# Post-norm decoder layer on one core: low parts of the softmax shifts formed on GpSimd, two distinct parts of q and k turned and the third copied by DMA, all queues reordered

### What is the reference?

```python
def attn(x, Wqkv, q_norm_w, k_norm_w, Wo):            # NH = 16, HD = 32
    q, k, v = jnp.split(x @ Wqkv, 3, axis=-1)
    q, k = rmsnorm(q, q_norm_w), rmsnorm(k, k_norm_w)
    ...                                               # heads, rope on q and k
    scores = jnp.where(mask, einsum('bqhd,bkhd->bhqk', q, k) * scale, -inf)
    o = jnp.einsum('bhqk,bkhd->bqhd', jax.nn.softmax(scores, axis=-1), v)
    return o.reshape(b, s, h) @ Wo

def xattn(q, k, v):                                   # 8 heads over d, no mask
    qk = jnp.einsum('bdm,bdn->bmn', qh, kh) * scale
    return jnp.einsum('bmn,bcn->bcm', softmax(qk), vh)

x = layernorm(x + attn(x, ...))
x = layernorm(x + xattn(x, ctx_2048, ctx_2048))
x = layernorm(x + quant_dequant(x) @ quant_dequant(weight).T)
```

### Which lines change?

- Shifts: VectorE now writes the scaled maxima twice, in f32 (`unit1`, `unit2`) and in f16 (the high part), and no longer forms the low part. GpSimd subtracts (`shift_low`, `self_low`), and the turn of the two parts is a VectorE step of its own (`shift_turn`, `self_turn`) that can stand elsewhere in the order.
- Parts of q and k: only the two distinct parts are written (one ScalarE copy instead of two for each of q and k, `part_high`). Two heads share one 128x128 turn, so `parts_T` makes 16 turns a batch, into two PSUM banks instead of four. `self_stack` still makes four copies, of 64 rows instead of 96. The third row block of `qs` and of `ks` is filled by one DMA each, from SBUF to SBUF (`copy_part`, 32 rows of 4 KB), and the first self scores wait for both.
- The orders of all five queues and the PSUM banks are others, in the filling, the loop and the draining. In the loop `cross_scores_T` 0 and 1 stand at stage 5 and all other `cross_scores_T` and all `probs` at stage 6, where before `cross_scores_T` 0 to 4 and `probs` 0 to 8 stood at stage 5. The largest stage is still 7.

The diff, with the order of SyncE for the loop; the other orders are left out.

```diff
@@ -88,7 +88,7 @@
         y16 = sb("y16", [P, D], F16)
         ropeA, ropeB = sb("ropeA", [P, NH, 2, HH]), sb("ropeB", [P, NH, 2, HH])
         junk = sb("junk", [P, D], BF16)
-        qkn = [sb(f"qkn{i}", [P, NH, 3, HD], F16) for i in range(2)]
+        qkn = [sb(f"qkn{i}", [P, NH // 2, 2, 2, HD], F16) for i in range(2)]
         va = [sb(f"va{i}", [P, NH, HD]) for i in range(2)]
         sums_of = sb("sums_of", [P, KC, HD])
         qs = sb("qs", [SROWS + 2, NH, P], F16)
@@ -112,6 +112,7 @@
         yout = sb("yout", [P, D])
 
         ssq, rms = sb("ssq", [P, 2]), sb("rms", [P, 2])
+        unit1, unit2 = sb("unit1", [P, NH]), sb("unit2", [P, GROUPS, 16])
         nm1, sh1 = sb("nm1", [P, NH]), sb("sh1", [P, 2, NH], F16)
         sh1T = sb("sh1T", [P, 32], F16)
         nm2, sh2 = sb("nm2", [P, GROUPS, 16]), sb("sh2", [P, GROUPS, 2, 16], F16)
@@ -141,6 +142,7 @@
         d_kst = [sem(f"d_kst{g}") for g in range(GROUPS)]
         d_qpair = [sem(f"d_qpair{g}") for g in range(GROUPS)]
         d_kpair = [sem(f"d_kpair{g}") for g in range(GROUPS)]
+        d_copied = [sem(f"d_copied{k}") for k in range(2)]
         d_sh1_stored, d_sh1 = sem("d_sh1_stored"), sem("d_sh1")
         d_sh2_stored = [sem(f"d_sh2_stored{g}") for g in range(GROUPS)]
         d_sh2 = [sem(f"d_sh2_{g}") for g in range(GROUPS)]
@@ -195,65 +197,65 @@
             return out
 
         SP_STEPS = steps("""
-            ld_x:0@0 st_kpair:0@4 ld_kpair:0@4 st_sh1:0@1 ld_sh1:0@1 st_x2:0@2 st_kpl:0@4
-            st_qpl:0@2 ld_qst:0@5 ld_kpair:1@4 ld_qpair:1@4 ld_x2r:0@6 ld_kst:0@5 st_sh2:0@5
-            ld_sh2:0@5 st_qpair:0@2 ld_qst:1@5 ld_cx:0@3 st_sh2:1@5 ld_qpair:0@3 ld_kst:1@5
-            ld_sh2:1@5 st_out:0@7""")
+            ld_x:0@0 ld_qpair:0@4 st_kpair:0@4 st_sh1:0@1 ld_kpair:0@4 ld_qst:1@6 ld_sh1:0@1
+            st_sh2:1@6 ld_kst:1@6 st_sh2:0@5 ld_kpair:1@4 st_x2:0@2 st_kpl:0@4 ld_sh2:1@6
+            ld_qpair:1@4 st_qpl:0@3 copy_part:0@0 copy_part:1@0 ld_kst:0@5 ld_cx:0@3 ld_sh2:0@5
+            ld_qst:0@5 st_qpair:0@2 ld_x2r:0@6 st_out:0@7""")
...
@@ -261,7 +263,7 @@
                   ("self_pv", 0): "pvo", ("proj_o", 0): "wo", ("context_T", 0): "vT",
                  ("quant_T", 0): "xdT"}
         OPENS.update({(name, k): f"{turn}{k}" for name, turn, n in (
-            ("parts_T", "tqk", 4), ("self_scores", "s1m", KC), ("self_scores_T", "s1t", KC), ("ffn", "ffn", NQ))
+            ("parts_T", "tqk", 2), ("self_scores", "s1m", KC), ("self_scores_T", "s1t", KC), ("ffn", "ffn", NQ))
             for k in range(n)})
         OPENS.update({("cross_scores_T", n): f"sc{n}" for n in range(N_SC)})
         OPENS.update({("cross_scores", n): f"mxa{n}" for n in range(N_MX)})
@@ -827,6 +826,10 @@
 
             return banks[BANK[name]]
 
+        def part(k, slot):
+
+            return qkn[k][:, :, :, slot, :].rearrange("p i e d -> p e i d")
+
         def both(n):
 
             low, high = BANK[f"mxa{n}"], BANK[f"mxb{n}"]
@@ -950,6 +953,12 @@
                 sp.dma_start(qst[0:PRODUCTS * XD, GH * g:GH * (g + 1), :],
                              qpl_d[b.idx()].rearrange("(j g d) r n -> g (d r) j n", g=GROUPS, d=XD)[g]).then_inc(d_qst[g], 16)
 
+            def copy_part(b, k):
+                sp.wait_ge(*freed(f"tqk{k}", b))
+                sp.sem_inc(passed_sp, 1)
+                rows = (qs, ks)[k]
+                sp.dma_start(rows[2 * HD:3 * HD], rows[HD * k:HD * (k + 1)]).then_inc(d_copied[k], 16)
+
             def st_sh1(b, _):
                 sp.wait_ge(s_sh1, b.n(1, 1))
                 sp.sem_inc(passed_sp, 1)
@@ -1006,7 +1015,7 @@
             run(sp, SP_FILL, SP_STEPS, SP_DRAIN, {
                 "ld_x": ld_x, "ld_cx": ld_cx, "st_kpl": st_kpl, "ld_kst": ld_kst, "ld_qst": ld_qst,
                 "ld_kpair": ld_kpair, "ld_qpair": ld_qpair, "st_kpair": st_kpair, "st_qpair": st_qpair,
-                "st_sh1": st_sh1, "ld_sh1": ld_sh1, "st_sh2": st_sh2, "ld_sh2": ld_sh2,
+                "copy_part": copy_part, "st_sh1": st_sh1, "ld_sh1": ld_sh1, "st_sh2": st_sh2, "ld_sh2": ld_sh2,
                 "st_x2": st_x2, "st_qpl": st_qpl, "ld_x2r": ld_x2r, "st_out": st_out,
                 "ld_w": ld_w, "ld_consts": ld_consts, "ld_wo": ld_wo, "ld_wf": ld_wf})
             sp.wait_ge(d_out, 16 * BATCH)
@@ -1058,8 +1067,8 @@
 
             def part_low(b, k):
                 pool.wait_ge(s_part_h, b.n(2, k + 1))
-                g_.tensor_tensor(qkn[k][:, :, 2 - k, :], ropeA[:].rearrange("p h a d -> p h (a d)"),
-                                 qkn[k][:, :, 0, :], ALU.subtract).then_inc(s_part_l, 1)
+                g_.tensor_tensor(part(k, 1 - k), ropeA[:].rearrange("p (e i) a d -> p e i (a d)", e=2),
+                                 part(k, k), ALU.subtract).then_inc(s_part_l, 1)
 
             def causal(b, c):
                 pool.wait_ge(*freed(f"s1m{c}", b))
@@ -1080,6 +1089,14 @@
                 else:
                     pool.wait_ge(s_k2, b.n(1, 1))
                     g_.tensor_tensor(kpl[:, 2, :], cx_rest[:], kpl[:, 1, :], ALU.subtract).then_inc(s_k3, 1)
+
+            def shift_low(b, g):
+                pool.wait_ge(s_h2, b.n(GROUPS, g + 1))
+                g_.tensor_tensor(sh2[:, g, 1, :], unit2[:, g, :], sh2[:, g, 0, :], ALU.subtract).then_inc(s_l2, 1)
+
+            def self_low(b, _):
+                pool.wait_ge(s_h1, b.n(1, 1))
+                g_.tensor_tensor(sh1[:, 1, :], unit1[:], sh1[:, 0, :], ALU.subtract).then_inc(s_l1, 1)
 
             def oT_low(b, _):
                 pool.wait_ge(s_oTh, b.n(1, 1))
@@ -1124,7 +1141,7 @@
             run(pool, POOL_FILL, POOL_STEPS, POOL_DRAIN, {
                 "mean_square": mean_square, "layer_rstd": layer_rstd, "rope_sum": rope_sum,
                 "part_low": part_low, "mask": mask, "causal": causal, "context_rest": context_rest,
-                "oT_low": oT_low, "add_cross": add_cross, "cross_scale": cross_scale, "quant_unit": quant_unit, "quant_round": quant_round, "query_low": query_low})
+                "oT_low": oT_low, "shift_low": shift_low, "self_low": self_low, "add_cross": add_cross, "cross_scale": cross_scale, "quant_unit": quant_unit, "quant_round": quant_round, "query_low": query_low})
 
 
         @block.scalar
@@ -1156,10 +1173,9 @@
 
             def part_high(b, k):
                 act.wait_ge(s_rope, b.n(2, k + 1))
-                act.wait_ge(*full(f"tqk{2 * k + 1}", b, -1))
-                src = ropeA[:].rearrange("p h a d -> p h (a d)")
-                a.activation(qkn[k][:, :, 0, :], src, ACT.Copy)
-                a.activation(qkn[k][:, :, 1 + k, :], src, ACT.Copy).then_inc(s_part_h, 1)
+                act.wait_ge(*full(f"tqk{k}", b, -1))
+                a.activation(part(k, k), ropeA[:].rearrange("p (e i) a d -> p e i (a d)", e=2), ACT.Copy)\
+                 .then_inc(s_part_h, 1)
 
             def value(b, _):
                 for point in last_of(
@@ -1173,13 +1189,16 @@
             def self_stack(b, i):
 
                 for point in last_of(
-                        full(f"tqk{i}", b),
+                        full(f"tqk{i // 2}", b),
                         full(f"s1t{2 * (i % 2) + 1}", b, -1),
                 ):
                     act.wait_ge(*point)
-                dst = (qs, ks)[i // 2][0:SROWS, 8 * (i % 2):8 * (i % 2) + 8, :]
-                a.activation(dst, at(f"tqk{i}")[0:SROWS, :].bitcast(F16).rearrange("p (h t) -> p h t", h=8), ACT.Copy)\
-                 .then_inc(bank_free[BANK[f"tqk{i}"]], 1)
+                half_rows = slice(2 * HD * (i % 2), 2 * HD * (i % 2 + 1))
+                dst = (qs, ks)[i // 2][0:2 * HD, 8 * (i % 2):8 * (i % 2) + 8, :]
+                copy = a.activation(dst, at(f"tqk{i // 2}")[half_rows, :].bitcast(F16)
+                                    .rearrange("p (h t) -> p h t", h=8), ACT.Copy)
+                if i % 2:
+                    copy.then_inc(bank_free[BANK[f"tqk{i // 2}"]], 1)
 
             def scores_out(b, c):
                 act.wait_ge(*full(f"s1m{c}", b))
@@ -1323,30 +1342,36 @@
             def cross_max(b, n):
                 dve.wait_ge(mx_full, b.n(N_MX, n + 1))
                 p, c = n // KC, n % KC
+                if n % (PG * KC) == 0:
+                    dve.wait_ge(s_h2, b.n(GROUPS, p // PG + 1 - GROUPS))
                 cols = nm2[:, p // PG, :].rearrange("m (l q c) -> m l q c", l=PG, q=2)[:, p % PG, :, c]
                 v.tensor_reduce(cols, both(n), AX.X, ALU.max, negate=True).then_inc(mx_free, 1)
 
             def cross_shift(b, g):
 
                 dve.wait_ge(mx_free, b.n(N_MX, N_MX // GROUPS * (g + 1)))
+                v.tensor_scalar(unit2[:, g, :], nm2[:, g, :], 1.0 / SHIFT_UNIT, None, ALU.mult)
                 v.tensor_scalar(sh2[:, g, 0, :], nm2[:, g, :], 1.0 / SHIFT_UNIT, None, ALU.mult).then_inc(s_h2, 1)
-                dve.wait_ge(s_h2, b.n(GROUPS, g + 1))
-                v.scalar_tensor_tensor(sh2[:, g, 1, :], nm2[:, g, :], 1.0 / SHIFT_UNIT, sh2[:, g, 0, :],
```

(119 more changed lines are left out.)

863 lines of the change are left out of this document (392 added, 471 removed), and 9 rows, old and new, of the table BANK.

### Where does the old version spend its time?

The page is one execution under the profiler, slowest core; times in us unless marked ns, Lnnn a source line. Parts: engine busy times, 40 slices in busy tenths (PEclk is TensorE's granted clock), DMA queues, the critical chain, the costliest instruction groups (busy, mean ns, idle before and its releaser), DMA issues.

```text
span 2873.7 us, 77579 instructions
## 1 busy us (share of the span) xinstructions
PE 2675.4 (93%) x20775; PEld 1347.1 (47%) x20775; DVE 2582.6 (90%) x4042; ACT 2244.6 (78%) x4039; POOL 1611.4 (56%) x2257
## 2 busy tenths in 40 slices
PE   5789999999999999999999999999999999999986
PEld 4554444445444444444444544444444444454321
DVE  7578999999999999999999999999999999998995
ACT  4457788888888888888888888888888888887765
POOL 3444655655655655555565665565555556555533
PEclk8799999999999999999999999999999999999998
DMA  2233544454444445445445444444544544543561
GB/s 92 83 121 100 172 148 136 137 155 141 143 143 143 147 135 154 142 140 151 136 138 153 143 139 146 143 145 136 151 146 138 151 137 139 153 143 109 161 186 46
DMA packets 382348, 396.92 MB, mean 138 GB/s; under 512 B 84417, under 2 KB 313793, under 8 KB 382145
## 3 DMA queue, kind: packets, MB, share of 16 engines
q1 hardware_dynamic: 382144, 394.95, 45.5%
HBM read 208.68 MB, written 186.12 MB: 137 GB/s over the span
## 4 chain that ended last, share of the span: by engine, by line
PE 45%; DVE 24%; issue 11%; SPq 10%; DMA 7%; POOL 1%; ACT 1%; DVEq 0%; POOLq 0%; ACTq 0%
PE psum L1647 10%; DVE nm L1327 10%; PE psum L1632 8%; PE psum L1488 7%; DMA xb<-x 6%; PE psum L1618 5%; PE psum L1481 3%; SPq L929 3%; PE psum L1542 3%; DVE sh L1334 2%; SPq L980 2%; DVE sh L1348 2%; PE psum L1663 2%; PE psum L1584 2%; PE psum L1664 2%
## 5 line engine op out<-in xcount | busy, mean ns | idle before, releaser
L1144 ACT ACTIVATE pp<-psum 128x512 f32<-128x512 f32 x2048 | 1146.5, 602 | 329.4 <-PE psum L1632 283.7
L1327 DVE TENSOR_REDUCE nm<-psum 128x2 f32<-128x1024 f32 x1024 | 1214.0, 1211 | 29.5 <-PE psum L1618 26.0
L1632 PE MATMUL psum<-qst,kst 98*128 98x512 f16 x2048 | 679.7, 386 | 13.3 <-DVE nm L1327 6.7
L1647 PE MATMUL psum<-pp,vT 128*17 128x512 f32 x4096 | 507.5, 597 | 0.4 <-ACT pp L1144 0.3
L1618 PE MATMUL psum<-kpair,qpair 64*128 64x512 bf16 x2048 | 361.9, 385 | 46.2 <-DVE nm L1327 36.2
L1488 PE MATMUL psum<-w_h,xT_h 128*128 128x512 f32 x768 | 387.0, 504 | 9.5 <-DVE xT_l L1356 6.0
L1067 POOL TENSOR_SCALAR_AFFINE_SELECT sm<-sm 128x512 f32<-128x512 f32 x256 | 163.0, 637 | 369.1 <-ACT sm L1187 368.9
L1632 PEld LDWEIGHTS psum<-qst,kst 98*128 98x128 bf16 x2048 | 169.2, 97 | 387.1 <-issue 232.1
L1488 PE MATMUL psum<-w_h,xT_l 128*128 128x512 f32 x768 | 307.7, 401 | 0.0
L1488 PE MATMUL psum<-w_l,xT_h 128*128 128x512 f32 x768 | 307.6, 401 | 0.0
L1618 PEld LDWEIGHTS psum<-kpair,qpair 64*128 64x128 f16 x2048 | 82.8, 93 | 385.3 <-issue 203.8
(11 more groups left out here) (152 smaller groups left out, 5100.8 us busy)
## 6 DMA issues: line engine op xcount, KB each, us to landing
qst<-q_rows SPq DMA_DIRECT2D x128, 320.0 KB, 3.7
kst<-k_rows SPq DMA_DIRECT2D x128, 320.0 KB, 3.6
kpair<-k_pair_rows SPq DMA_DIRECT2D x256, 128.0 KB, 3.0
qpair<-q_pair_rows SPq DMA_DIRECT2D x256, 128.0 KB, 2.9
k_rows<-kpl SPq DMA_DIRECT2D x64, 384.0 KB, 2.4
q_rows<-qpl SPq DMA_DIRECT2D x64, 384.0 KB, 2.6
k_pair_rows<-kpl SPq DMA_DIRECT2D x64, 384.0 KB, 2.6
q_pair_rows<-qpl SPq DMA_DIRECT2D x64, 384.0 KB, 2.7
```

The costliest lines, as they stand in the source:

```text
L1144: a.activation(pp[:, unit % 3, j, :], at(f"sc{n}"), ACT.Exp, scale=CROSS_SCALE).then_inc(st_free, 1)
L1327: v.tensor_reduce(cols, both(n), AX.X, ALU.max, negate=True).then_inc(mx_free, 1)
L1632: t.matmul(at(f"sc{n}"), kst[:, h, i * P:(i + 1) * P], qst[:, h, :], start=True, stop=True).then_inc(st_full, 1)
L1647: last = t.matmul(at(f"pv{g}")[32 * j:32 * j + XD + 1, :], vT[b.i][:, i, GROUPS * j + g, :], pp[:, unit % 3, j, :], start=(i == 0), stop=( ...
```

### How long did it take before?

| what | value |
|---|---|
| time, median of 3 runs | 2878.4 us (2870.08 to 2878.76) |
| the profiled execution: time, span of its core | 2875.41 us, 2873.7 us |
| PE busy (TensorE matmul) | 2675.4 us, 93% |
| PEld busy (TensorE weight load) | 1347.1 us, 47% |
| DVE busy (VectorE) | 2582.6 us, 90% |
| ACT busy (ScalarE) | 2244.6 us, 78% |
| POOL busy (GpSimd) | 1611.4 us, 56% |
| chain that ended last, by engine | PE 45%, DVE 24%, issue 11%, SPq 10%, DMA 7%, POOL 1%, ACT 1% |

### What happened to the run time?

Faster: a run takes 2.3% less time than it did.

The changed kernel takes 2808.72 us (median of 4 runs, 2808.42 to 2811.5) against 2876.15 us for the kernel before in the same comparison: a ratio of 0.9769, 95% interval 0.9758 to 0.9781. That is 67 us less. In the profiled executions the spans are 2873.7 and 2806.9 us.

What follows compares the result with a forecast made beforehand. The prediction took TensorE to set the loop's pace. From 2878 us it took 58 for the turns and 26 for VectorE's and ScalarE's relief, giving 2794, raised to 2802 us for new waits, range 2750 to 2850.

Steps and rivals of the forecast that it cites:

- Sixteen turns fewer: On TensorE, 16 of 32 turns a batch go, 0.90 us of the chain, 58 us over 64 batches, all on the path.
- ScalarE was to lose a copy: ScalarE loses one copy for each of q and k, 78.7 us of its time; not the first limit, frees buffers sooner.
- a quarter of TensorE's idle time: VectorE's and ScalarE's relief frees buffers for TensorE sooner: 0.4 us of its idle 1.7 us a batch, 26 us in all.
- VectorE was to shed 1.6 us a batch: VectorE loses three combinations a batch, 141.5 us, and gains three scalings, 38 us: about 103 us or 1.6 us a batch net.
- The filling and the draining: The two ends of the kernel were left as they are, give or take 10 us.
- the 84 us forecast for everything: Whole kernel: 58 us for the turns and 26 us for VectorE's and ScalarE's relief, before the allowance for new waits.
- TensorE's sum as the pace of the old loop: In the loop TensorE sets the pace, busy 384.6 us in 400 against VectorE's 373.0 us.
- The other side: Self scores or a late xb make TensorE wait 1.6 us more a batch: 102 us lost, about 2895 us; chance of slower 0.06.
- the 8 us set aside for new waits: Whole kernel: some of the gain is usually lost to new waits, so 2794 us was raised to 2802 us.

### Why the prediction held in time and missed in its terms

The forecast was 2802 us in a range of 2750 to 2850, and 2808.7 us was measured. The direction and the sum came out; the terms that made the sum did not.

**Main cause of the gain.** What made the kernel 67 us faster is work taken away, in an order that can use it. With the old work put back into the new order (32 turns a batch, a second ScalarE copy for each of q and k, low parts of the shifts on VectorE; the DMA copies stay) the kernel took 2882.9 us, 74 us more than the changed kernel and 5 us more than the kernel before. So the new order gains nothing by itself. Of the 74 us, 41 are one ScalarE copy for each of q and k that GpSimd's low part had to wait for, 31 are the 16 turns a batch on TensorE, and the low parts of the shifts are worth nothing (1 us, inside the scatter).

**Sixteen turns fewer were to give 58 us, all on the path: almost twice too much.** Each turn made twice in the changed kernel cost 31 us (2839.9 against 2808.7 us). The price was the length of 16 turns, 0.90 us, times all 64 batches. With the turns put back TensorE is busy 398.0 of 400 us and a batch is only 0.53 us longer, because part of the turns went into its idle time: it idles 5.4 us in 400 without them and 2.0 us with them.

**ScalarE was to lose a copy without being the first limit, worth, with VectorE's relief, a quarter of TensorE's idle time, 26 us: the mechanism was missed.** The removed copy was weighed as busy time of an engine that is busy 78%. As busy time it is free: an extra copy behind the one that GpSimd waits for changed nothing (2807.7 us). Put ahead of it, the same copy cost 41 us (2849.8 us). It stands in the chain from the rope sum over the high part (ScalarE) to the low part (GpSimd). In the trace a later low part of q runs beside two small VectorE steps that stand ahead of the rope terms of k; with the copy ahead they take 1.02 and 0.68 us, with the copy behind 0.49 and 0.22 us. The rope terms of k come later by that, and TensorE waits 0.4 us a batch for the bank that they give back. The profile of the kernel before had the clue, as the second copy (L1162) follows the first without a gap and GpSimd's low part is released by it:

```profile
L1061 POOL TENSOR_TENSOR qkn<-ropeA,qkn 128x512 f16<-128x512 f32 x128 | 148.4, 1160 | 47.3 <-ACT qkn L1162 47.2
```

**VectorE was to shed 1.6 us a batch: half of it came.** VectorE's busy time fell by 47 us, not 103. The combinations, which form the low parts of the shifts, were priced at the 651 and 908 ns they took in the trace. That was not their work: the shortest took 174 ns, and with the low parts back on VectorE in the new order the same instructions took 187 and 175 ns, in a kernel as fast as the changed one (2809.4 us). The rest of the length was a wait for GpSimd, counted as busy: in 52 of 64 batches the combination of the self shift ran beside one product of GpSimd, took 1.06 us and ended 0.03 us behind it. In the changed kernel other VectorE steps meet GpSimd instead. One grew from 458 to 1143 ns, 44 us in all, beside the low part; a 128x4 step grew from 172 to 452 ns, 18 us. The Trainium skill, "SBUF — State Buffer", "Summary: rules for kernel authors", says that when VectorE is in a 2-port mode, or has two SBUF inputs while the GpSimd operation reads SBUF, the second of the two to be issued is blocked in full until the first is done. The trace agrees for the combination, which has two inputs in SBUF and was issued 0.01 us behind the product. The step that grew to 1143 ns has one tile as its input, and no trace here shows its mode. It starts 0.42 us after GpSimd's, takes 1.27 us and ends 0.28 us behind it, where it takes 0.43 us by itself, so a part of its own time passes within the wait.

**The filling and the draining were to stay, give or take 10 us: they grew by 27 us.** The loop of 51 batches gained 94 us, more than the 84 us forecast for everything; the start gave back 5 us and the end 22 us. The end belongs to the new order: from the output of batch 54 to that of batch 63 it takes 304.4 us in the changed kernel, 303.3 us in the new order with all the old work, and 282.1 us in the kernel before. The windows over the two ends, kernel before and then changed kernel:

```profile
2588.00:2874.00 286.00, 241.23 (x1572) 85.21 (x1570) 233.49 (x369) 196.85 (x363) 124.10 (x175) 0.95 0.43 126
```

```profile
2499.00:2807.00 308.00, 256.65 (x1570) 84.94 (x1568) 230.95 (x374) 199.33 (x364) 129.66 (x196) 0.89 0.42 122
```

As many matmuls (1572 and 1570) take 15 us more of TensorE's time, and the mean granted clock is 0.89 against 0.95 of its 2.4 GHz; the loop runs at 1.00. Whether the lower clock made the end long, or longer waits at the end brought the clock down, no run tells apart.

**The pace of the old loop was not TensorE's work alone.** The forecast took TensorE's sum as the pace of the old loop. With half of the turns left out of the kernel before it took 2902.9 us, 25 us more, and TensorE's wait for the next x went from 9.9 to 14.3 us in 400. In the profiled execution 19 of 29 us are lost in 11 batches in which the granted clock was 0.93 to 0.96 instead of 1.00; the others are no shorter than in the kernel before either (85.4 against 84.9 us for two). So fewer turns alone gain nothing in the old order, and each piece's price (31 and 41 us) holds for the new one, in which that wait is gone. New order and fewer turns need each other. What the ScalarE copy alone would give in the old order was not tried.

**The other side** that was named, self scores waiting for the third rows' DMAs, did not come. In 1000 to 1400 us no TensorE wait on them is in the trace. What the copies cost at the ends was not tried by itself.

That the time landed 7 us from the forecast is luck in part. The turns were priced 27 us too high, the ScalarE copy and the shifts 16 us too low (26 against 42), and the 8 us set aside for new waits stood against 5 us that the new order cost. Behind these 5 us are a gain of 28 us in the loop and a loss of 35 us at the two ends in the profiled execution, and neither was priced.

### What carries over to other kernels?

When a change shortens an engine that is not the first limit, ask which wait its instruction stands in front of, not how busy the engine is: the same 0.6 us copy for each of q and k cost 41 us ahead of the one that GpSimd waits for and nothing behind it. Price an instruction by its shortest runs and look for what ran beside the long ones; the excess may be a wait that moves to another instruction when this one goes. When work is taken off TensorE, look at the granted clock too: with fewer turns in the old order it fell in 11 of 51 batches, which made the kernel slower. In a kernel of many batches split the time into start, loop and end before judging an order, since a gain per batch can be handed back at the ends.

### What did the runs show of the hardware?

A VectorE combination on 128x16 elements took 174 ns with no GpSimd instruction beside it and 1.06 us when it was issued 0.01 us behind a GpSimd product of 1.04 us; steps on 128x4 elements took 0.17 and 0.22 us by themselves and 1.06 and 0.68 us beside GpSimd's low part and mask. The trace shows all of it as busy time.

In the loop of the kernel before TensorE waited about 1.4 us for x in every second batch, 2.0 us at the most, and the granted clock stayed at 1.00, 2.4 GHz. With half of the turns left out of that kernel, 11 of 51 batches had a stretch at 1.2 GHz. Each stretch began within 1.5 us of the end of a wait for x of 2.0 to 2.8 us, though other waits of up to 2.5 us had none behind them, and such a batch was 1.4 to 2.8 us longer.

Weight loads of the turns took longer with fewer columns. Groups of weight loads by form, 1000 to 1400 us, kernel before and then changed kernel:

```profile
L1542 PEld LDWEIGHTS psum<-ident,qkn 128*96 128x96 f16 x320 | 21.6, 123 | 2.5
```

```profile
L1567 PEld LDWEIGHTS psum<-ident,qkn 128*128 128x128 f16 x160 | 9.0, 98 | 4.5 <-issue 2.3 <-ACT pp L1161 2.3
```

96 columns took 123 ns and 128 columns 98 ns; no other f16 load with fewer than 128 columns is in these traces. The Trainium skill, "TensorE: Matmul & The Clock Gate", "Weight-path perf modes — Fast Weight Load (FWL) and DoubleRow", says that the fast load is on when the number of weights is 128 and the input type is not FP32. The trace agrees: the full set of columns is the shorter load, though it is the larger one.
